# An attention stage's forward transforms placed between two rounds of statistics, its value weights' product in fewer operations, and a filter stage's block loads ahead of another stage's weights

**Profiler page.** How to read it: one execution, slowest core, us unless ns; L and a number is a source line. 1 busy time by engine, 2 the same in 40 slices (tenths; PEclk the granted TensorE clock), 3 DMA queues, 4 the chain that set the end, 5 groups by cost and what they waited for, 6 DMA issues and landing times.

```text
span 1021.7 us, 20655 instructions; the slowest of 8 cores (1008.6 to 1021.7 us)
## 1 busy us (share of the span) xinstructions
PE 767.7 (75%) x8412; PEld 551.6 (54%) x8412; DVE 556.8 (54%) x1557; ACT 257.9 (25%) x631; POOL 384.5 (38%) x512
## 2 busy tenths in 40 slices
PE   0279799999983067799999885066799998379656
PEld 0255756698872065476679774022244444359654
DVE  3757488756595837668857687631111212523332
ACT  0031012235665021102223756101111111153000
POOL 5885078726345971338825645300000000310000
PEclk9996789988975576889989985578799999588878
DMA  8641211020000291101100000298332100217771
GB/s 216 138 50 33 54 37 49 26 71 2 2 2 0 76 100 39 49 18 50 48 2 2 2 1 1 56 235 159 90 94 59 51 1 2 47 37 154 146 138 29
DMA packets 84619, 60.46 MB, mean 59 GB/s; under 512 B 49128, under 2 KB 69772, under 8 KB 84396
## 3 DMA queue, kind: packets, MB, share of 16 engines
q1 hardware_dynamic: 84525, 59.14, 26.8%
HBM read 47.30 MB, written 8.86 MB: 55 GB/s over the span
## 4 chain that ended last, share of the span: by engine, by line
PE 60%; DVE 22%; ACT 6%; issue 4%; SPq 4%; DMA 3%; POOL 2%; DVEq 0%; ACTq 0%
PE bank L1177 6%; PE bank L1065 5%; PE bank L1032 4%; PE bank L1195 4%; PE bank L1254 3%; PE bank L990 3%; PE bank L1272 3%; PE bank L1010 3%; PE bank L1134 3%; PE bank L1044 3%; DVE low_columns L389 2%; SPq L572 2%; DMA x_rows<-scratch_x 2%; DVE low_columns L417 2%; PE bank L940 2%
## 5 line engine op out<-in xcount | busy, mean ns | idle before, releaser
L702 POOL TENSOR_TENSOR columns<-columns 128x128 f32<-128x128 f32 (+1 forms) x272 | 121.1, 447 | 77.6 <-DVE columns L1418 75.6
L1418 DVE TENSOR_TENSOR columns<-bank,columns 128x384 f32<-128x384 f32 (+1 forms) x272 | 126.6, 538 | 18.0 <-PE bank L1032 17.9
L1177 PE MATMUL bank<-x_rows,up_mats 120*128 120x512 f32 x160 | 79.3, 640 | 33.6 <-DMA x_rows<-scratch_x 33.6
L1629 DVE SCALAR_TENSOR_TENSOR columns<-bank,columns 128x512 f32<-128x512 f32 x40 | 26.1, 689 | 143.6 <-ACT columns L884 143.6
L604 POOL TENSOR_TENSOR columns<-columns 128x132 f32<-128x132 f32 (+4 forms) x76 | 62.1, 817 | 100.8 <-DVE columns L1468 90.0
L333 PE MATMUL bank<-low_columns 128*128 128x8 f32 (+2 forms) x72 | 16.0, 343 | 108.9 <-DVE low_columns L389 60.0
L759 POOL MEMSET columns<- 128x12544 f32 x1 | 10.6, 10551 | 205.4 <-DVE low_columns L1634 205.4
L333 PEld LDWEIGHTS bank<-low_columns 128*128 128x128 f32 x72 | 14.3, 278 | 111.0 <-DVE low_columns L417 50.3
L1177 PEld LDWEIGHTS bank<-x_rows,up_mats 120*128 120x128 f32 x160 | 30.5, 201 | 76.8 <-issue 61.3
L1032 PE MATMUL bank<-columns,low_columns 96*128 96x384 bf16 (+1 forms) x272 | 64.5, 336 | 6.2 <-DVE columns L1418 2.0
L714 POOL TENSOR_TENSOR low_columns<-low_columns 128x8 f32<-128x8 f32 (+1 forms) x32 | 64.0, 2003 | 9.2 <-DVE low_columns L362 7.3
(11 more groups left out here) (206 smaller groups left out, 1540.0 us busy)
## 6 DMA issues: line engine op xcount, KB each, us to landing
x_rows<-scratch_x SPq DMA_DIRECT2D x24, 418.8 KB
columns<-in_w3r SPq DMA_DIRECT2D x12, 520.0 KB, 11.5
columns<-in_w3i SPq DMA_DIRECT2D x12, 520.0 KB, 13.4
columns<-scratch_xb SPq DMA_DIRECT2D x32, 192.0 KB
scratch_xn<-columns SPq DMA_DIRECT2D x8, 512.0 KB, 3.7
columns<-scratch_xn SPq DMA_DIRECT2D x8, 512.0 KB, 11.1
low_columns<-in_w3r SPq DMA_DIRECT2D x4, 520.0 KB, 12.1
low_columns<-in_w3i SPq DMA_DIRECT2D x4, 520.0 KB, 13.9
```

Of the source, the lines that this page charges most:

```text
L702: nc.gpsimd.tensor_tensor(form(1), form(0), form(1), add).then_inc(S["comb_ready"], 1)
L1177: mm(bank[k % 4][:, :], up_mats[0:3 * RX, 128 * shifts:128 * shifts + 128], at_part(x_rows, BLK * (k % (2 * NB)) + 3 * shifts, [[NP_, 4], ...
L1418: v.tensor_tensor(sb[:, o:o + n], bank[(0, 1, 2, 7)[c % 4]][:, 0:n], sb[:, x:x + n], mult).then_inc(S["bx_ready"], 1)
```

**Old kernel.**

| what | value |
| --- | --- |
| time, median of 3 runs (lowest, highest) | 1020.03 us (1018.44, 1021.68) |
| the profiled execution's own time, and its span | 1023.47 us, 1021.7 us |
| busy share of PE, DVE, POOL, ACT | 75%, 54%, 38%, 25% |
| chain that ended last, share of PE, DVE, ACT | 60%, 22%, 6% |
| layer 0: statistics end, row transform begins, column transform ends | 40.12, 45.78, 64.37 us |
| layer 0: the loop's first product, its last sum's end | 70.89, 103.35 us |
| one product of the loop on DVE (L1367), mean | 1.214 us |
| half of the skip scores on PE (L975), before full clock | 3.55 us |
| layer 2: one 1,024-element operation of the normalisation on DVE (L399 to L402) | 1.15 to 1.35 us |

**Task.**

```python
def reference(x, ...):          # x: 2 x 32 x 128 x 128, float32
    x = x + conv0(gn(x))        # layer 0 and 1: attention over 32 images in the spectral domain
    x = x + conv1(gn(x))
    x = x + conv2(gn(x))        # layer 2: + bias, up by 2, 12 x 12 filter, leaky relu, filter, down
    x = x + conv3(gn(x))        # layer 3: all channels mixed by one weight for each mode
    return x

def gn(v):                      # 32 groups of 4 neighbouring columns; mean and variance over all images
    g = v.reshape(B, H, W, 32, C // 32)
    return ((g - mean(g, (1, 2, 4))) / sqrt(var(g, (1, 2, 4)) + 1e-5)).reshape(v.shape)

def conv01(x):                  # layer 0 and 1
    xn = inorm(x)               # each image to mean 0 and variance 1, times g, plus b
    k, q, v = (spectral(xn, w) + skip(xn) for w in (wK, wQ, wV))   # 32 heads, q and k at half size
    p = softmax(q @ k.T / 64) @ v
    a = inorm(spectral(p, wP) + skip(p) + x)
    m = gelu(inorm(spectral(inorm(a), wM0)) + skip)
    m = inorm(spectral(m, wM1)) + skip
    return inorm(m) + a

def spectral(x, w):             # rfft2, low modes times w, summed over channels, irfft2
    return irfft2(einsum("bimn,iomn->bomn", rfft2(x)[low modes], w))

def conv2(x, bias, up, dn):
    x = repeat2(x + bias)
    x = leaky_relu(conv(x, up), 0.2) * sqrt(2)
    return conv(x, dn)[:, :, ::2, ::2]
```

**Change tried.** Layers 0 and 1: TensorE's row transform and a quarter of the column transform stand ahead of `pe_mean`, a second quarter between `pe_mean` and `pe_var`, the rest behind. ScalarE takes its root behind the copies of the row transform. The per-head factors are computed in two parts inside the round. The value weights' small sums come first on GpSimd; ScalarE adds the skip weights to the factors, so that GpSimd's 15 operations of 128x576 become 8. GpSimd makes 7 of the 9 third products instead of 5, and the skip scores and two other transforms move earlier in the loop. Layer 2: the bias goes into the centre that is subtracted (three operations ahead, one fewer in each quarter), and the first two weight loads of layer 3 stand behind block groups 3 and 5.

```diff
...
             if k == 2:
                 dve.wait_ge(S["bias_loaded"], 16)
+                link(nc.vector.reciprocal(sb[:, DV:DV + 32], sb[:, RS:RS + 32]), dve, "dve")
+                groups = [[0, NI], [1, 32]]
+                link(nc.vector.tensor_tensor(at(CENTRE, [[32, NI], [1, 32]]), at(BI, [[1, NI], [0, 32]]), at(DV, groups), mult), dve, "dve")
+                link(nc.vector.tensor_tensor(at(CENTRE, [[32, NI], [1, 32]]), at(MN, groups), at(CENTRE, [[32, NI], [1, 32]]), sub), dve, "dve")
                 img, pad, grp = [[128, 8], [4, 32], [1, 4]], [[NP_, 8], [4, 32], [1, 4]], [[0, 8], [1, 32], [0, 4]]
                 for q in range(4):
                     o, x = XP + HALO + 8 * NP_ * q, XR + 1024 * q
-                    link(nc.vector.tensor_tensor(at(o, pad), at(x, img), at(MN, grp), sub), dve, "dve")
-                    link(nc.vector.tensor_tensor(at(o, pad), at(o, pad), at(RS, grp), mult), dve, "dve")
-                    eight = at(o, [[NP_, 8], [1, 128]])
-                    nc.vector.tensor_tensor(eight, eight, at(BI + 8 * q, [[1, 8], [0, 128]]), add).then_inc(S["xp2_raw"], 1)
+                    link(nc.vector.tensor_tensor(at(o, pad), at(x, img), at(CENTRE + 256 * q, [[32, 8], [1, 32], [0, 4]]), sub), dve, "dve")
+                    nc.vector.tensor_tensor(at(o, pad), at(o, pad), at(RS, grp), mult).then_inc(S["xp2_raw"], 1)
                 return
             if k < 2:
                 img, grp = [[128, 8], [4, 32], [1, 4]], [[0, 8], [1, 32], [0, 4]]
...
                                                sb[:, s_at + n - n0:s_at + n - n0 + 1], sb[:, c_at + n - n0:c_at + n - n0 + 1], mult, add)
             return last
-        ZOWN = 4
+        ZOWN = 2
         NKP = 17
         NU = NI // 4
         UPS = [(a, b) for a in range(2) for b in range(2)]
...
                         lo = 64 * a + 32 * part
                         sp.dma_start(at(WB[c], [[KR * 65, NO], [1, KR * 65]], lo, lo + 32), src).then_inc(S[f"w_loaded{c}"], 16)
-            load_weights(0)
-            load_weights(1)
             for u in range(2, NU):
                 load_blocks(u)
+                if u in (3, 5):
+                    load_weights((u - 3) // 2)
             sp.wait_ge(S["gn_ready"], 1)
             load_weights(2)
             for c in (3, 4):
...
+                for j, op in ((0, add), (1, sub)):
+                    o = VW + NQ * j
+                    tt(sb[0:32, o:o + 64], sb[0:32, o:o + 64], sb[0:32, VF + 64 * j:VF + 64 * j + 64], op)
+                    last = nc.gpsimd.tensor_scalar(sb[0:32, o:o + 64], sb[0:32, o:o + 64], 0.5, None, mult)
+                last.then_inc(S["v_summed"], 1)
+
                 q, k = QK, QK + 2 * NA
                 for j in range(4):
                     o, p = QK + NA * j, QKF + 32 * j
...
                 n = NQ
-                w_v, w_p = sb[:, VP + 2 * L:VP + 2 * L + 1], sb[:, VP + 2 * L + 1:VP + 2 * L + 2]
-                for j, op in ((0, add), (1, sub)):
-                    o = VW + n * j
-                    tt(sb[0:32, o:o + 64], sb[0:32, o:o + 64], sb[0:32, VF + 64 * j:VF + 64 * j + 64], op)
-                    ts(sb[0:32, o:o + 64], sb[0:32, o:o + 64], 0.5, None, mult)
+                gp.wait_ge(S["v_terms"], L + 1)
                 vr, vi, pr, pi = VW, VW + n, PW, PW + n
                 tmp, fr, fi = BF, BF + n, BF + 2 * n
                 col = lambda o: sb[:, o:o + n]
-                ts(col(fr), col(pr), w_v, None, mult)
-                ts(col(fi), col(pi), w_v, None, mult)
-                for o, a, c, op in ((fr, vr, pr, add), (fr, vi, pi, sub), (fi, vr, pi, add), (fi, vi, pr, add)):
+                tt(col(fr), col(vr), col(pr), mult)
+                tt(col(fi), col(vi), col(fi), mult)
+                tt(col(fr), col(fr), col(tmp), add)
+                for o, a, c, op in ((fr, vi, pi, sub), (fi, vr, pi, add)):
                     tt(col(tmp), col(a), col(c), mult)
                     tt(col(o), col(o), col(tmp), op)
-                for o, a in ((fr, vr), (fi, vi)):
-                    ts(col(tmp), col(a), w_p, None, mult)
-                    tt(col(o), col(o), col(tmp), add)
                 nc.gpsimd.tensor_tensor(col(BF), col(fr), col(fi), add).then_inc(S["b_form"], 1)
                 gp.wait_ge(S["b_form"], L + 1)
...
                     act.wait_ge(S["params_loaded"], 80)
                     nc.scalar.activation(sb[0:96, SEL:SEL + 512].bitcast(bf16), sb[0:96, SELF:SELF + 1024], ACT.Copy).then_inc(S["sel_cast"], 1)
-                whole_round(act, "act", 32)
+                act.wait_ge(S["v_summed"], L + 1)
+                n = NQ
+                w_v, w_p = sb[:, VP + 2 * L:VP + 2 * L + 1], sb[:, VP + 2 * L + 1:VP + 2 * L + 2]
+                nc.scalar.activation(sb[:, BF:BF + n], sb[:, VW:VW + n], ACT.Copy, scale=w_p).then_inc(S["vp_ready"], 1)
+                nc.scalar.activation(sb[:, BF + 2 * n:BF + 3 * n], sb[:, PW:PW + n], ACT.Identity, bias=w_p)
+                act.wait_ge(S["vp_ready"], L + 1)
+                nc.scalar.activation(sb[:, VW:VW + n], sb[:, VW:VW + n], ACT.Identity, bias=w_v).then_inc(S["v_terms"], 1)
                 act.wait_ge(S["lines_stored"], 16)
...
                     k = L * NU + u
                     act.wait_ge(S["g_psum"], k + 1)
                     nc.scalar.activation(sb[:, GG + u * 512:GG + u * 512 + 512], bank[u % 2][:, :], ACT.Copy).then_inc(S["g_ready"], 1)
+                act_std(act, 32)
                 act.wait_ge(S["a_form"], L + 1)
                 act.wait_ge(S["g_ready"], NU * (L + 1))
...
             pe.wait_ge(S["consts_loaded"], 16)
             for L in range(NL):
                 whole_round(pe, "pe", 32)
-                whole_round(pe, "pe", 32)
                 for u in range(NU):
...
                         n = 4 * u + j
                         last = mm(bank[u % 2][:, 128 * j:128 * j + 128], sb[:, XA + 128 * n:XA + 128 * n + 128], cst(C_FA, 128), start=True, stop=True)
                     last.then_inc(S["g_psum"], 1)
-                pe.wait_ge(S["g_ready"], NU * (L + 1))
-
-
-                for u in range(4):
+
+                def columns_out(u):
+
+                    pe.wait_ge(S["g_ready"], NU * L + 2 * u + 2)
                     for j in range(8):
                         for ri in range(2):
                             for half in range(2):
...
                                           cst((C_X21, C_X22)[ri] + NX2 * half, NX2), start=ri == 0, stop=ri == 1, skip_group_check=True)
                     last.then_inc(S["x2_psum"], 1)
+                columns_out(0)
+                pe_mean(pe, 32)
+                columns_out(1)
+                pe_var(pe, 32)
+                columns_out(2)
+                columns_out(3)
+
                 def xb(u):
                     if u >= 2:
...
                         last.then_inc(S["gout_psum"], 1)
                 pe.wait_ge(S["t_ready"], L + 1)
+                skip_scores(0)
                 for j in range(KJ):
                     k = L * KJ + j
...
                             last = mm(bank[4][32 * r:32 * r + 32, 0:256], at(X2 + NI * (tf + j), [[1, 32]]), sb[:, o:o + 256],
                                       start=j + f == 0, stop=j == KJ - 1 and f == 2, skip_group_check=True)
                     last.then_inc(S["z_used"], 1)
-                    if j < 2:
-                        skip_scores(j)
-                    elif j in (4, 6):
-                        xb(j // 2)
+                    if j == 0:
+                        skip_scores(1)
+                    elif j in (1, 2):
+                        xb(j + 1)
                 pe.wait_ge(S["mixT_in"], L + 1)
                 for c in range(8):
...
             def after(n):
                 dve.wait_ge(S["dve_order"], n)
-            def head_factors(L):
+            def head_factors(L, part):
                 hp = lambda p: sb[:, HP + L * HROW + p:HP + L * HROW + p + 8]
                 R = lambda r, n=8: sb[:, r:r + n]
                 table = lambda p: sb[:, PR + L * PROW + p:PR + L * PROW + p + 32]
-                L_(v.scalar_tensor_tensor(R(R_GO), hp(HP_QS), 64.0, hp(HP_KS), mult, mult))
-                for r, w00, ws, bs in ((R_Q0, HP_Q00, HP_QS, HP_BQ), (R_K0, HP_K00, HP_KS, HP_BK)):
-                    L_(v.tensor_tensor(R(r), hp(w00), hp(ws), add))
-                    L_(v.scalar_tensor_tensor(R(r), R(r), par(L, P_B), hp(bs), mult, add))
+                if part == 0:
+                    L_(v.scalar_tensor_tensor(R(R_GO), hp(HP_QS), 64.0, hp(HP_KS), mult, mult))
+                    for r, w00, ws, bs in ((R_Q0, HP_Q00, HP_QS, HP_BQ), (R_K0, HP_K00, HP_KS, HP_BK)):
+                        L_(v.tensor_tensor(R(r), hp(w00), hp(ws), add))
+                        L_(v.scalar_tensor_tensor(R(r), R(r), par(L, P_B), hp(bs), mult, add))
+                    return
                 L_(v.scalar_tensor_tensor(R(R_CT), R(R_Q0), 64.0, R(R_K0), mult, mult))
                 L_(v.tensor_tensor(R(R_SS), hp(HP_PS), hp(HP_VS), mult))
```

(16 more changed lines are left out.)

**Outcome.** New time over old: 0.9597, so faster.

The changed kernel took 979.07 us (978.28 to 979.78, 4 runs) against 1020.86 us (1018.44 to 1024.14, 4 runs) of the kernel before on the same chip: a ratio of 0.9597, 95% interval 0.9573 to 0.9621, 41.8 us less. The profiled execution took 978.54 us, its span is 976.8 us.

The account below looks back on a forecast made before the run. Single engines wait in turn where the change acts, so the prediction followed the chain of waits: 15 + 12 + 5 + 16 = 48 us, from 1020 to about 973 us, range 962 to 988.

Parts of the forecast that it names:

- Layer 2, forecast 16 us net: Layer 2: with eight weight transfers behind block group 2, TensorE's 15.24 us wait and 2 us slow restart go; start 1 us later.
- Layer 1's front, forecast 15 us: Layer 1, image statistics to scaling: row transform and part of the column transform leave the chain, 13 us, plus head factors, 2.
- the head factors: Layer 1's front: they no longer precede the group statistics, 2 us off.
- Layer 0, forecast 12 us for the front and 2.5 for the loop: Layer 0: same order as layer 1, but ScalarE's copies wait for GpSimd's first weight sums, so 12 us; loop about 2.5.
- just in time: Layer 0: the value form, ready 11 us earlier, would just meet the earlier loop's need for the value weights.
- The value form, forecast ready 11 us earlier: GpSimd's value weights: seven operations of 15 go, eight products took 11.79 us, so the form should be ready 11 us earlier.
- The loops, forecast 5 us in both layers: Layers 0 and 1: skip scores fill the first product's wait, VectorE makes 20 products, not 22; about 2.5 us each.

**Why the prediction held in sum and missed in two terms.**

I had predicted 973 us, 962 to 988; the kernel took 979.07 where the kernel before took 1020.86. The main cause is two waits of TensorE that were waits for the order in which things were written. With the eight weight transfers alone put back ahead of the block groups of layer 2 the kernel took 996.89 us; with the two statistics rounds alone put back ahead of the forward transforms in layers 0 and 1 it took 998.56 us. That is 17.8 and 19.5 us of the 41.8.

- **Layer 2, forecast 16 us net: held.** I had said that TensorE stood for block group 2 because eight transfers were issued ahead of it and shared the DMA engines. Upsampling to last output fell from 192.6 to 174.5 us, and the start came 1.6 us later, as the centre's three operations cost more than the first quarter saves: 16.5 us. With the transfers back ahead, the wait came back at 15.82 us. Some 7 us of it were the issues of the eight transfers alone, which filled the queue; the rest was a slower landing, 26 us where the changed kernel needed 17 at most.
- **Layer 1's front, forecast 15 us: the mechanism held, the term was off.** The order gave what I had said and more, image statistics to scaled modes 24.1 to 7.8 us where I had taken 13 off, and the head factors 2.4 us. The step that failed is one that I put at nothing: what GpSimd's earlier, shorter product would do to VectorE's normalisation ahead of all this. The group statistics to the image statistics went from 28.1 to 33.3 us. The sum is 13.5 us; that it lies so near 15 is luck in part, as one miss hid the other. The cause is GpSimd: with the one-input operations gone from the head of its product, six of the eight operations that are left fell beside VectorE's normalisation, and operations with two inputs in SBUF held each other up, 1.23 us against 2.31. With TensorE's transforms taken out from beside the normalisation the stretch stayed at 33.2 us; with GpSimd's products held until it was over it fell to 27.6; with the old 15 operations it took 29.5, so most of the 5.2 us is the price of the shorter form. The Trainium skill, SBUF — State Buffer, section "Who interferes with whom", states that a VectorE instruction with two SBUF inputs contends with a GpSimd instruction that reads SBUF, through a shared read interface. The trace agrees: beside the same products the statistics, one input each, took 6.29 us for 32 (6.28 in layer 3 without them), and there the products took 1.41.
- **Layer 0, forecast 12 us for the front and 2.5 for the loop: 7.4 and 2.2.** The step that failed is the size of the front's term. ScalarE's copies wait behind the first sums of weights, which land at 28.4 us, so TensorE's row transform stood from 30.4 to 35.7 us; and the spread and the head factors, small operations beside GpSimd's products with up to 1.45 us each, took 7.0 us up to the root's inverse on the profiled core. But behind it stands another: I took the front by itself. With ScalarE's value terms moved behind the copies, the front gave 14.1 us, more than forecast, yet the loop grew from 34.4 to 40.2 us and the kernel took 978.88. What limits the layer then is GpSimd's chain from the weights to the split value form, and ScalarE's copies queued behind that. I had named that chain and called it "just in time". In the changed kernel ScalarE's copies behind the split were done at 71.4 us and TensorE asked for the transform that waits for them at 75.06, so by my estimate from these two times a shorter front could not give more than 3.6 us; in that run the layer gained 0.9.
- **The value form, forecast ready 11 us earlier: held,** 58.0 against 69.5 us on the profiled cores, and it was worth more than the sum said. I had given it no term of its own. With GpSimd's old 15 operations and the new order TensorE stood for 12.62 us in the loop, and the kernel took 989.95 us: in layer 0 the whole gain was gone, 61.7 us against 60.8 before. The new order made this chain critical, and the shorter form is what let layer 0 profit from it. So the three losses, 17.8, 19.5 and 10.9 us, are not shares of one sum: together they are more than 41.8.
- **The loops, forecast 5 us in both layers:** 2.2 and 1.9, that is 4.1. No run took the skip scores' new place and VectorE's two products fewer apart, so what each gave stays open.

My terms were 15 + 12 + 5 + 16 = 48; the stages gave 13.5 + 7.4 + 4.1 + 16.5 = 41.5.

**What to carry to other kernels.**

An engine that does its work in the order in which it is written waits for the first blocked instruction; look in the trace for work whose inputs were there long before, on compute engines and on the DMA queue alike, and write it ahead of the wait. When such a front moves by 15 us, ask which chain off the critical path it must now meet, and size the front and that chain together: a stretch that gets shorter alone can be worth nothing. With GpSimd's products held back layer 1's normalisation got 5.7 us shorter, with ScalarE's value terms moved layer 0's front got 6.7 us shorter, and the kernel stayed at 978.5 and 978.9 us. And when GpSimd's work becomes shorter or earlier, lay its two-input operations over VectorE's to see what they now fall beside.

**What the runs showed of the hardware.**

VectorE's 128x1024 operations on two SBUF inputs went from 1.23 to some 2.31 us, and GpSimd's 128x576 products from 1.41 to some 2.27, when both ran. The two then went in step: in layer 1's normalisation GpSimd's products began at 331.16, 333.51, 335.84 and 338.19 us and VectorE's operations at 332.09, 334.55, 336.77 and 339.23, one of each every 2.3 us.

Small operations lost more in proportion. With the products held until the normalisation was over, every other one of five 128x8 head factors took 1.25 to 1.27 us where it had taken 0.16 to 0.23, and ended as a GpSimd product ended, while the products kept their 1.41. The five together took 4.3 us instead of 1.1. Of what these traces show, a chain of short, dependent operations is the worst thing to put there.

GpSimd's operations with one tensor input were milder: beside them in the kernel before VectorE's normalising operations took 1.21 to 1.65 us, while two of GpSimd's 128x576 ones took 5.26 us together; the same two in layer 0, with VectorE nearly idle, took 3.54.

The issue of one of layer 3's weight transfers on SyncE's queue took 0.61 to 2.38 us in the changed kernel, four at a time, and 1.19 to 5.74 with eight in a row. So the order of transfers there costs time by the issues alone: with the eight ahead the next block group's first issue began at 668.07 us, where it began at 660.86 without them.
